# Fixed-point feed-forward: which engine reads the bank and fixes the number, and which makes the segment

## The chip, the cores and the metric

The kernel runs on one core of one Trainium2 chip. The metric is the device time of one execution in microseconds (us). Its engines run their own queues of instructions, in order, and meet through semaphores: PE (TensorE, matrix products into PSUM), DVE (VectorE), ACT (ScalarE), POOL (GpSimd) and SP (SyncE, which here issues most of the DMAs).

## The reference, cut to what matters

The model has two layers, each with gated cross-attention and a gated feed-forward, on x of 16 batches x 100 positions x 256 channels. The change lies in the last piece, layer 1's feed-forward, whose numbers are rounded to multiples of 1/256 at every step and whose GELU is a chord between 33 exact points, 0.25 apart:

```python
def float2fix(x, mantissa_bits):
    s = jnp.float32(2.0 ** mantissa_bits)
    q = jnp.round(x * s) / s
    return x + jax.lax.stop_gradient(q - x)

def pwlin_gelu_basic(x, mantissa_bits_in, mantissa_bits_out):
    xq = float2fix(x, mantissa_bits_in)
    y = jnp.interp(xq, _PWL_X, _PWL_Y)          # 33 points of the exact GELU on [-4, 4]
    y = jnp.where(xq > 4.0, xq, jnp.where(xq < -4.0, jnp.float32(0.0), y))
    return float2fix(y, mantissa_bits_out)

h = jnp.einsum('bsd,df->bsf', x, w1) + b1       # 256 -> 1024
h = float2fix(h, 8); h = pwlin_gelu_basic(h, 8, 8); h = float2fix(h, 8)
out = jnp.einsum('bsf,fd->bsd', h, w2) + b2     # 1024 -> 256
return float2fix(out, 8)
...
x = x + jnp.tanh(g_ffn[1]) * _L1_ffn_ref(_layernorm(x, axis=-1), ...)
```

## The kernel before

Four stages follow each other: layer 0's attention, its routed experts, layer 1's attention, and the fixed-point feed-forward, which takes the last 110 us. No scheduler is at work: each engine's function writes its instructions in the order in which they run, and semaphores with counted waits join them.

The feed-forward takes the batches in four quads (q) of four batches, 400 columns; each quad has eight tiles (f) of 128 of the 1024 hidden rows. Tile number k = 8q + f runs from 0 to 31. For tile k:

- PE's `hidden_tile(k)` (L1009) puts the first product into one of two PSUM banks of `rows_ps`. For k >= 2 it waits until the bank's last reader, tile k - 2's, is done (L1005).
- ACT's `add_bias(k)` (L705) reads the bank, adds the bias and writes `raw`; `fix(k)` (L713) adds the constant ROUND, 1.5 x 2^23 / 256, so that float32's own rounding leaves a multiple of 1/256: `fixed`.
- DVE's `segment(k)` (L1605) takes ROUND + SEG/2 off again and adds SEG_ROUND, 1.5 x 2^23 x 0.25, so that the sum is rounded to a multiple of 0.25: `seg`, the left end of the chord.
- ACT's `segment_ends(k)` (L721) runs Gelu twice, at the left and the right end: `g0`, `g1`. POOL (L497) subtracts them: the chord's rise.
- DVE's `offset(k)` (L1613), `rise(k)` (L1620), `make_chord(k)` (L1626) and `fix_hidden(k)` (L1634) put the chord together and round it into `hidden`.
- PE's `output_tiles(k)` (L1024) accumulates the second product over a quad's eight tiles.

PE's loop runs hidden_tile(k), then output_tiles(k - 4); in rounds 4 to 6 a `turn_group` (L995, 16 products that turn the normalised rows of four batches) stands between the two, and in round 6 of each quad from the second on `turn_outputs` (L1038) turns the finished quad. hidden_tile(0) and (1) run earlier, inside the attention's last steps. DVE's loop runs, in round k: segment(k), fix_hidden(k-2), rise(k-1), in every quad from the second on at f = 4 two `fix_sum` (L1641), offset(k), in round 0 `invert(7)`, in rounds 0 to 2 a `normalise_group` (L1227, four batches, whose third one waits for the first of these turn_groups), make_chord(k-1), and at f = 6 and 7 one `add_final` (L1646, adds to x out of PSUM). ACT's loop runs one tile ahead of DVE with add_bias and fix: add_bias(0), fix(0), then in round k add_bias(k+1), fix(k+1), in round 0 `root(7)` (L504, the square roots for three normalise_groups, whose table has to be loaded, and Gelu's after it), segment_ends(k), and in rounds 2 to 4 a `read_group` (L642) that takes a turn_group's result. `read_sum` (L732) reads a quad's sums.

All these SBUF tiles are cut out of one tensor, so the rows of the trace show most of them as expert_w, and names such as fixed and seg are told apart by their lines. The rings raw, fixed, seg, g0, g1 and chord have three buffers each (DEEP).

## Time and profile before

| what | value |
|---|---|
| median of 3 runs | 939.67 us (938.64 to 942.64) |
| the profiled execution | 942.33 us |
| its span, first to last instruction | 940.3 us |
| mean granted TensorE clock in it | 0.963 |
| busy in the span: PE, DVE, ACT, POOL | 884.1, 648.2, 463.2, 91.4 us |
| the chain that ended last, by engine | PE 68%, DVE 18%, ACT 5%, issue 4%, DMA 3% |

A row of the timeline gives the start and the length in us, the engine, the line, the operation, the tile written and the tiles read, partitions x columns, how many instructions are merged (x2), and in brackets how long the engine stood idle before and what ended that. An instruction's length includes the time it is held up after it was issued. A following one may start before the listed end, so steps are best read from start to start. PEld is PE's weight load, which runs beside its products.

### The profile page before, as it was taken

The numbers are of one execution on the slowest core, as the hardware profiler recorded it, in microseconds if no ns is written. First come the engines' busy times: TensorE is split into PE (matmuls) and PEld (weight loads), VectorE is DVE, ScalarE is ACT, GpSimd is POOL, SyncE is SP. The second block draws the span as 40 slices with busy tenths as digits, with TensorE's granted clock in tenths as the row PEclk, the third lists the DMA queues.
The fourth block names the chain that finished last, engine by engine and source line by source line (L and its number), as shares of the span: only waits on it lengthen the run. The fifth ranks groups of instructions, "written<-read, shape, count | busy, mean of one in ns | idle before, by whom it ended". The sixth has DMA issues, their size and how long they took to land.

```text
span 940.3 us, 22316 instructions
## 1 busy us (share of the span) xinstructions
PE 884.1 (94%) x8507; PEld 635.6 (68%) x8507; DVE 648.2 (69%) x1626; ACT 463.2 (49%) x974; POOL 91.4 (10%) x73
## 2 busy tenths in 40 slices
PE   5799999999998999999999989999999999879996
PEld 4366666667567988988888746666666665545553
DVE  4769999889962433233234567898888886468997
ACT  3356576757544221111122327566665574468884
POOL 1100110010100000000000001001001000014442
PEclk9789999999988999999999979999999998899999
DMA  6767777676745434444342574565754543000001
GB/s 155 150 145 160 152 163 149 139 149 150 152 123 165 176 135 164 147 138 175 137 139 102 99 149 79 108 140 113 166 107 83 117 79 62 2 1 1 18 18 35
DMA packets 106711, 109.20 MB, mean 116 GB/s; under 512 B 22735, under 2 KB 98059, under 8 KB 106507
## 3 DMA queue, kind: packets, MB, share of 16 engines
q1 hardware_dynamic: 103291, 105.84, 46.5%
q10 hardware_dynamic: 3316, 1.95, 0.8%
q8 instruction: 69, 1.13, 0.5%
q14 instruction: 35, 0.29, 0.1%
HBM read 60.32 MB, written 1.64 MB: 66 GB/s over the span
## 4 chain that ended last, share of the span: by engine, by line
PE 68%; DVE 18%; ACT 5%; issue 4%; DMA 3%; SPq 0%; POOL 0%; DVEq 0%; ACTq 0%
PE st_ps L979 11%; PE rows_ps L885 8%; PE st_ps L901 7%; PE st_ps L964 6%; PE rows_ps L964 6%; PE o_ps L918 5%; DVE rowmax L1332 4%; PE st_ps L771 3%; PE st_ps L775 3%; PE o_ps L829 3%; PE a_ps L837 3%; DMA stack<-mT 2%; DVE expert_w L1605 2%; PE a_ps L868 2%; DVE expert_w L1626 2%
## 5 line engine op out<-in xcount | busy, mean ns | idle before, releaser
L1332 DVE TENSOR_REDUCE rowmax<-rows_ps 100x1 f32<-100x361 f32 x512 | 247.6, 525 | 59.7 <-PE rows_ps L885 59.1
L575 ACT ACTIVATE probs<-st_ps 128x400 f32<-128x400 f32 (+1 forms) x384 | 165.4, 511 | 112.3 <-PE st_ps L901 111.9
L885 PE MATMUL rows_ps<-stack 96*128 96x361 bf16 x512 | 135.9, 335 | 15.9 <-DVE rowmax L1332 9.1
L492 POOL TENSOR_TENSOR parts<-krest,parts 128x722 bf16<-128x722 f32 x32 | 47.5, 1483 | 728.4 <-ACT parts L548 728.4
L979 PE MATMUL st_ps<-expert_w,stack 128*100 x512 | 116.0, 379 | 0.0
L901 PE MATMUL st_ps<-stack 99*128 99x100 bf16 x1536 | 99.5, 215 | 6.9 <-DMA stack<-mT 5.3
L901 PEld LDWEIGHTS st_ps<-stack 99*128 99x128 bf16 x1536 | 87.3, 102 | 26.1 <-DMA stack<-mT 6.8
L885 PEld LDWEIGHTS rows_ps<-stack 96*128 96x128 bf16 x512 | 42.1, 101 | 92.2 <-DVE rowmax L1332 41.5
L648 ACT ACTIVATE stack<-stack 128x800 f32<-128x800 f32 x32 | 27.9, 870 | 143.1 <-DVE stack L1400 143.1
L979 PEld LDWEIGHTS st_ps<-expert_w,stack 128*100 128x100 f32 x512 | 83.0, 167 | 22.5 <-issue 0.5
L918 PE MATMUL o_ps<-probs,v 128*32 128x100 f32 (+1 forms) x3072 | 93.3, 260 | 0.0
L918 PEld LDWEIGHTS o_ps<-probs,v 128*32 128x32 f32 (+1 forms) x3072 | 67.6, 113 | 13.4 <-ACT probs L575 5.7
L511 ACT ACTIVATE v<-st_ps 128x256 f32<-128x256 f32 (+1 forms) x96 | 33.5, 382 | 58.7 <-PE st_ps L775 58.7
L771 PE MATMUL st_ps<-wv,ctxT 128*128 128x256 f32 (+1 forms) x192 | 57.3, 409 | 0.8 <-DVE x L1424 0.8
L1424 DVE SCALAR_TENSOR_TENSOR x<-st_ps,weight_all,x 100x256 f32<-100x256 f32 x32 | 15.5, 484 | 56.7 <-PE st_ps L979 56.4
L497 POOL TENSOR_TENSOR expert_w<-expert_w 128x400 f32<-128x400 f32 x32 | 42.5, 1328 | 110.2 <-ACT expert_w L721 110.2
L1009 PE MATMUL rows_ps<-xnT_all,expert_w 128*128 128x400 f32 x128 | 49.6, 512 | 1.4 <-ACT expert_w L705 1.4
L548 ACT ACTIVATE parts<-krest 128x1444 bf16<-128x1444 f32 x32 | 45.5, 1421 | 10.7 <-DVE krest L1277 6.3
L775 PE MATMUL st_ps<-wv,ctxT 64*128 64x256 f32 (+1 forms) x192 | 46.7, 445 | 0.0
L837 PE MATMUL a_ps<-ctxT,wk 128*128 128x361 f32 x128 | 45.7, 480 | 0.0
L721 ACT ACTIVATE expert_w<-expert_w,gelu_bias 128x400 f32<-128x400 f32 x64 | 36.6, 619 | 16.9 <-DVE expert_w L1605 16.9
L1400 DVE TENSOR_TENSOR stack<-rows_ps,eb 128x800 f32<-128x800 f32 x16 | 15.9, 991 | 42.2 <-PE rows_ps L964 41.1
(166 smaller groups left out, 1343.9 us busy)
## 6 DMA issues: line engine op xcount, KB each, us to landing
stack<-parts SPq DMA_DIRECT2D x256, 172.9 KB, 4.4
stack<-in_e_w SPq DMA_DIRECT2D x21, 1024.0 KB, 5.0
parts<-in_e_w SPq DMA_DIRECT2D x11, 1024.0 KB, 5.1
expert_w<-in_e_w SPq DMA_DIRECT2D x16, 512.0 KB, 4.6
context<-in_ctx SPq DMA_DIRECT2D x32, 192.0 KB, 3.6
context<-in_ctx SPq DMA_DIRECT2D x32, 78.8 KB, 2.9
context<-in_ctx SPq DMA_DIRECT2D x32, 64.0 KB, 2.3
expert_w<-in_f_w SPq DMA_DIRECT2D x2, 1024.0 KB, 6.5
```

The lines of the kernel that those rows point to most:

```text
L492: pool.tensor_tensor(parts[n % 2][:, 5, :, S:SW], krest[:], parts[n % 2][:, 3, :, S:SW], ALU.subtract)\
L575: act.activation(probs[c % P_BUFS][0:rows, kt, :], st_ps[0:rows, kt, 0:CHUNK * S], ACT.Exp, scale=SCALE).then_inc(exp_done, 1)
L771: pe.matmul(st_ps[0:rows, kt, 0:C], ctxT[n % 2][:, 0, kt * KSTEP:kt * KSTEP + rows], wv[:, 0, :], start=True, stop=False)
L775: pe.matmul(st_ps[0:rows, kt, 0:C], ctxT[n % 2][half, 1, kt * KSTEP:kt * KSTEP + rows], wv[half, 1, :], start=False, stop=True).then_inc(v ...
L837: pe.matmul(a_ps[:, g, 0:SC], wk[:, 0, g * 128:(g + 1) * 128], ctxT[n % 2][:, 0, :], start=True, stop=False)
L885: pe.matmul(rows_ps[:, j, 0:SC], stack[r][0:SROWS, of_head(h, 0, 128)], stack[r][0:SROWS, of_head(h, S, SC)], start=True, stop=True).then_ ...
L901: last = pe.matmul(st_ps[:, kt, j * S:(j + 1) * S], stack[r][:, of_head(h, S + kt * KSTEP, 128)], stack[r][:, of_head(h, 0, S)], start=Tru ...
L918: last = pe.matmul(o_ps[j * VW:(j + 1) * VW, c * S:(c + 1) * S], v[n % 2][0:rows, kt, at:at + VW], probs[c % P_BUFS][0:rows, kt, j * S:(j ...
L964: last = pe.matmul(h_ps[j][:, half, (f % 4) * S:(f % 4 + 1) * S], w1[r][:, g, f * 128:(f + 1) * 128], xnT_all[:, g, b, 0:S], start=(g == 0 ...
L979: last = pe.matmul(y_ps, act_hid[j][:, f, :], w2[:, f, e, :], start=(f == 0), stop=(f == FT - 1))
L1009: last = pe.matmul(rows_ps[:, f % H_BANKS, 0:N], f_w1[:, g, f * 128:(f + 1) * 128], xnT_all[:, g, QUAD * q:QUAD * (q + 1), 0:S], start=(g ...
L1332: dve.tensor_reduce(rowmax[:, h:h + 1], rows_ps[0:S, j, 0:SC], AX.X, ALU.max)\
```

## The change

DVE's `segment(k)` becomes `fix_input(k)`: it reads the PSUM bank itself, adds the bias and a constant, ROUND - SEG/2, in one operation, and writes `fixed`. ACT's add_bias and fix go, and `segment(k)` is now ACT's: one addition of SEG_ROUND - ROUND. ACT no longer runs a tile ahead; its round k is read_sum where one is due, segment(k), in round 0 root(7), segment_ends(k). `raw` and its semaphore go. PE's hidden_tile(k) waits for fix_input(k - 2), where it waited for add_bias(k - 2). fix_input(k) waits for the first product of its tile and for segment(k - 3), and rise's constant takes up the SEG/2.

```diff
                 for b in range(B, 2 * B + 2):
                     step(1, b)
 
-                def add_bias(k):
-                    f, p = k % FT, k % DEEP
-                    act.wait_ge(fh_made, k + 1)
-                    act.activation(raw[p], rows_ps[:, f % H_BANKS, 0:N], ACT.Identity, bias=fb1[:, f:f + 1])\
-                        .then_inc(raw_made, 1)
-
-                def fix(k):
+                def segment(k):
                     p = k % DEEP
-                    act.wait_ge(raw_made, k + 1)
+                    act.wait_ge(fixed_made, k + 1)
                     if k >= DEEP:
                         act.wait_ge(offset_made, k - DEEP + 1)
-                    act.activation(fixed[p], raw[p], ACT.Identity, bias=round_bias[:]).then_inc(fixed_made, 1)
+                    act.activation(seg[p], fixed[p], ACT.Identity, bias=round_bias[:]).then_inc(seg_made, 1)
 
                 def segment_ends(k):
                     p = k % DEEP
...
 
                 act.wait_ge(biases_made, 2)
                 act.wait_ge(consts, 4)
-                add_bias(0)
-                fix(0)
                 for k in range(TILES):
-                    if k >= FT + LAG - 1 and (k + 1) % FT == LAG:
+                    if k >= FT + LAG and k % FT == LAG:
                         for g in range(G):
-                            read_sum((k + 1) // FT - 1, g)
-                    if k + 1 < TILES:
-                        add_bias(k + 1)
-                        fix(k + 1)
+                            read_sum(k // FT - 1, g)
+                    segment(k)
                     if k == 0:
                         root(7)
                     segment_ends(k)
...
                         pe.wait_ge(ffn_in, 16 * 3)
                         pe.wait_ge(rows_read, NH * 2 * B)
                     if k >= H_BANKS:
-                        pe.wait_ge(raw_made, k - H_BANKS + 1)
+                        pe.wait_ge(fixed_made, k - H_BANKS + 1)
                     if f == 0 and q >= 1:
                         pe.wait_ge(xg_read, 2 * (3 + q))
                     for g in range(G):
...
                 dve.memset(ones[:], 1.0).then_inc(consts, 1)
                 dve.memset(gelu_bias[:, 0:1], -SEG_ROUND).then_inc(consts, 1)
                 dve.memset(gelu_bias[:, 1:2], SEG - SEG_ROUND).then_inc(consts, 1)
-                dve.memset(round_bias[:], ROUND).then_inc(consts, 1)
+                dve.memset(round_bias[:], SEG_ROUND - ROUND).then_inc(consts, 1)
 
                 def x_stats(batches):
                     for b in range(batches.start, batches.stop):
...
                     add_to_x(2 * B - 1, piece)
                 add_eps(7, x_steps, 4 * 2 * B)
 
-                def segment(k):
-                    p = k % DEEP
-                    dve.wait_ge(fixed_made, k + 1)
+                def fix_input(k):
+                    f, p = k % FT, k % DEEP
+                    dve.wait_ge(fh_made, k + 1)
                     if k >= DEEP:
-                        dve.wait_ge(ends_made, 2 * (k - DEEP + 1))
-                    dve.tensor_scalar(seg[p], fixed[p], ROUND + SEG / 2, SEG_ROUND, ALU.subtract, ALU.add)\
-                        .then_inc(seg_made, 1)
+                        dve.wait_ge(seg_made, k - DEEP + 1)
+                    dve.tensor_scalar(fixed[p], rows_ps[:, f % H_BANKS, 0:N], fb1[:, f:f + 1], ROUND - SEG / 2,
+                                      ALU.add, ALU.add).then_inc(fixed_made, 1)
 
                 def offset(k):
                     p = k % DEEP
...
                     p = k % DEEP
                     dve.wait_ge(offset_made, k + 1)
                     dve.wait_ge(rise_made, k + 1)
-                    dve.scalar_tensor_tensor(out=chord[p], in0=chord[p], scalar=ROUND, in1=g1[p],
+                    dve.scalar_tensor_tensor(out=chord[p], in0=chord[p], scalar=ROUND - SEG / 2, in1=g1[p],
                                              op0=ALU.add, op1=ALU.mult).then_inc(risen, 1)
 
                 def make_chord(k):
...
                 for k in range(TILES + 2):
                     q, f = k // FT, k % FT
                     if k < TILES:
-                        segment(k)
+                        fix_input(k)
                     if 2 <= k:
                         fix_hidden(k - 2)
                     if 1 <= k <= TILES:
```

ACT at the start of the feed-forward, before: the two additions of tiles 0 and 1 (L705, L713), then root(7) with the load of its table (L504) and the load for Gelu (L721).

```order
L705 ACTIVATE expert_w<-rows_ps,fb 128x400 [waits fh_made,consts,biases_made]
L713 ACTIVATE expert_w<-expert_w,round_bias 128x400 [waits raw_made]
L705 ACTIVATE expert_w<-rows_ps,fb 128x400 [waits fh_made]
L713 ACTIVATE expert_w<-expert_w,round_bias 128x400 [waits raw_made]
L504 ACT_TABLE_LOAD
L504 ACTIVATE rstd<-rstd 100x12 [waits eps_added]
L721 ACT_TABLE_LOAD
L721 ACTIVATE expert_w<-expert_w,gelu_bias 128x400 [waits seg_made]
L721 ACTIVATE expert_w<-expert_w,gelu_bias 128x400
```

After: segment(0) is L706, root(7) L503, Gelu L714.

```order
L706 ACTIVATE expert_w<-expert_w,round_bias 128x400 [waits fixed_made,consts,biases_made]
L503 ACT_TABLE_LOAD
L503 ACTIVATE rstd<-rstd 100x12 [waits eps_added]
L714 ACT_TABLE_LOAD
L714 ACTIVATE expert_w<-expert_w,gelu_bias 128x400 [waits seg_made]
L714 ACTIVATE expert_w<-expert_w,gelu_bias 128x400
L706 ACTIVATE expert_w<-expert_w,round_bias 128x400 [waits fixed_made]
L714 ACTIVATE expert_w<-expert_w,gelu_bias 128x400 [waits seg_made]
L714 ACTIVATE expert_w<-expert_w,gelu_bias 128x400
```

The wait for the first product is gone from ACT; a wait for DVE's fixed_made stands in front of both table loads.

DVE in rounds 1 and 2, before: L1605 is segment, L1620 rise, L1613 offset, L1227 normalise_group, L1626 make_chord, L1634 fix_hidden.

```order
L1605 TENSOR_SCALAR expert_w<-expert_w 128x400 [waits fixed_made]
L1620 SCALAR_TENSOR_TENSOR expert_w<-expert_w 128x400 [waits rise_made,offset_made]
L1613 SCALAR_TENSOR_TENSOR expert_w<-expert_w 128x400 [waits seg_made]
L1227 TENSOR_SCALAR parts<-x,mv,rstd 100x256 [waits xg_turned,rstd_made]
L1227 TENSOR_SCALAR parts<-x,mv,rstd 100x256 x3
L1626 SCALAR_TENSOR_TENSOR expert_w<-expert_w 128x400 [waits risen]
L1605 TENSOR_SCALAR expert_w<-expert_w 128x400 [waits fixed_made]
L1634 TENSOR_SCALAR expert_w<-expert_w 128x400 [waits chord_made]
```

After, in the same place: L1594 is fix_input, L1609 rise, L1602 offset, L1216 normalise_group, L1615 make_chord, L1623 fix_hidden.

```order
L1594 TENSOR_SCALAR expert_w<-rows_ps,fb 128x400 [waits fh_made]
L1609 SCALAR_TENSOR_TENSOR expert_w<-expert_w 128x400 [waits rise_made,offset_made]
L1602 SCALAR_TENSOR_TENSOR expert_w<-expert_w 128x400 [waits seg_made]
L1216 TENSOR_SCALAR parts<-x,mv,rstd 100x256 [waits xg_turned,rstd_made]
L1216 TENSOR_SCALAR parts<-x,mv,rstd 100x256 x3
L1615 SCALAR_TENSOR_TENSOR expert_w<-expert_w 128x400 [waits risen]
L1594 TENSOR_SCALAR expert_w<-rows_ps,fb 128x400 [waits fh_made]
L1623 TENSOR_SCALAR expert_w<-expert_w 128x400 [waits chord_made]
```

The order of DVE's own steps is the same; what reads the bank, and so what frees it for PE, now stands behind the normalise_group and make_chord of the round before.

## Rows read from the trace of the kernel before

**Rows 1.** Busy time by stretch: us, then each engine's (instructions), PEclk, DMA.
```profile
856.00:880.00 24.00, 24.00 (x78) 13.32 (x77) 24.00 (x44) 19.66 (x36) 10.96 (x9) 1.00 0.00 0
```
**Rows 2.** Timeline of one steady tile, DVE, POOL and ACT.
```profile
859.16 0.56 DVE L1626 SCALAR_TENSOR_TENSOR expert_w<-expert_w 128x400 f32<-128x400 f32 x1
859.26 1.36 POOL L497 TENSOR_TENSOR expert_w<-expert_w 128x400 f32<-128x400 f32 x1 [1.49 <-ACT expert_w L721]
859.65 1.20 DVE L1605 TENSOR_SCALAR expert_w<-expert_w 128x400 f32<-128x400 f32 x1
...
860.77 0.35 DVE L1634 TENSOR_SCALAR expert_w<-expert_w 128x400 f32<-128x400 f32 x1
860.88 1.15 ACT L721 ACTIVATE expert_w<-expert_w,gelu_bias 128x400 f32<-128x400 f32 x2 [0.51 <-DVE expert_w L1605]
861.04 0.56 DVE L1620 SCALAR_TENSOR_TENSOR expert_w<-expert_w 128x400 f32<-128x400 f32 x1
...
862.01 0.56 DVE L1626 SCALAR_TENSOR_TENSOR expert_w<-expert_w 128x400 f32<-128x400 f32 x1
```
**Rows 3.** Timeline, PE's weight loads between which its products lie.
```profile
857.24 1.20 PEld L1009 LDWEIGHTS rows_ps<-xnT_all,expert_w 128*128 128x128 f32 x4
...
859.92 1.20 PEld L1009 LDWEIGHTS rows_ps<-xnT_all,expert_w 128*128 128x128 f32 x4
...
873.70 0.13 PEld L1038 LDWEIGHTS st_ps<-ident,expert_w 128*100 128x100 f32 x1
...
874.80 0.97 PEld L1009 LDWEIGHTS rows_ps<-xnT_all,expert_w 128*128 128x128 f32 x4
```
**Rows 4.** Waits from 800 us on: who for whom, us in total, times, longest.
```profile
PEld a_ps L1024 <- DVE expert_w L1634: 11.3, 16, 1.9
```
**Rows 5.** Groups by shape, 829 to 941: busy us, mean ns, idle before.
```profile
L713 ACT ACTIVATE expert_w<-expert_w,round_bias 128x400 f32<-128x400 f32 x32 | 20.1, 629 | 1.0
...
L1302 DVE TENSOR_TENSOR expert_w<-a_ps,expert_w 100x256 f32<-100x256 f32 x1 | 0.4, 424 | 2.7 <-PE a_ps L868 2.7
```
**Rows 6.** Timeline, an operation that reads PSUM while POOL works.
```profile
926.54 1.36 POOL L497 TENSOR_TENSOR expert_w<-expert_w 128x400 f32<-128x400 f32 x1 [1.49 <-ACT expert_w L721]
926.93 0.74 DVE L1646 SCALAR_TENSOR_TENSOR x<-st_ps,tg,x 100x512 f32<-100x512 f32 x1
```
**Rows 7.** Timeline of the feed-forward's start.
```profile
832.23 1.28 ACT L504 ACT_TABLE_LOAD   x1
...
833.50 0.36 DVE L1605 TENSOR_SCALAR expert_w<-expert_w 128x400 f32<-128x400 f32 x1
...
833.85 1.28 ACT L721 ACT_TABLE_LOAD   x1
...
834.64 1.38 DVE L1227 TENSOR_SCALAR parts<-x,mv,rstd 100x256 f32<-100x256 f32 x4
835.15 1.15 ACT L721 ACTIVATE expert_w<-expert_w,gelu_bias 128x400 f32<-128x400 f32 x2
...
836.83 1.61 PE L1009 MATMUL rows_ps<-xnT_all,expert_w 128*128 128x400 f32 x4 [1.37 <-ACT expert_w L705]
...
838.27 1.93 PE L995 MATMUL a_ps<-turn,parts 100*128 100x101 f32 x16
...
841.11 0.35 DVE L1605 TENSOR_SCALAR expert_w<-expert_w 128x400 f32<-128x400 f32 x1
...
843.25 1.51 PE L1009 MATMUL rows_ps<-xnT_all,expert_w 128*128 128x400 f32 x4
```
**Rows 8.** Busy time by stretch around the start.
```profile
828.00:830.00 2.00, 0.42 (x3) 0.23 (x3) 0.79 (x4) 0.66 (x3) 0.00 (x0) 1.00 0.00 0
...
831.00:832.00 1.00, 1.00 (x4) 0.58 (x3) 0.42 (x1) 0.97 (x3) 0.00 (x0) 0.50 0.00 0
```
**Rows 9.** Timeline of the last tile on DVE.
```profile
927.60 0.53 DVE L1605 TENSOR_SCALAR expert_w<-expert_w 128x400 f32<-128x400 f32 x1
...
932.10 0.37 DVE L1634 TENSOR_SCALAR expert_w<-expert_w 128x400 f32<-128x400 f32 x1
```

More of the change, by code:

```diff
@@ L171, in flamingo_kernel @@
         PAIRS = QUAD // 2
-        f_w1, f_w2, wo1, bo1, oT, biased, raw, fixed, seg, g0, g1, chord, hidden, sums, y = carve(
-            (G * F, FT * C, G * C, C, G * S, C) + 6 * (DEEP * N,) + (RING_H * N, G * N, G * N))
+        f_w1, f_w2, wo1, bo1, oT, biased, fixed, seg, g0, g1, chord, hidden, sums, y = carve(
+            (G * F, FT * C, G * C, C, G * S, C) + 5 * (DEEP * N,) + (RING_H * N, G * N, G * N))
         f_w1 = f_w1.rearrange("p (g n) -> p g n", g=G)
@@ L181, in several @@
             return [piece[:, i * size:(i + 1) * size] for i in range(count)]
-        raw, fixed, seg, g0, g1, chord = [several(piece, DEEP, N) for piece in (raw, fixed, seg, g0, g1, chord)]
+        fixed, seg, g0, g1, chord = [several(piece, DEEP, N) for piece in (fixed, seg, g0, g1, chord)]
         hidden = several(hidden, RING_H, N)
@@ L293, in flamingo_kernel @@
         fh_made = sem("fh_made")
-        raw_made = sem("raw_made")
         fixed_made = sem("fixed_made")
```

## The prediction

> **What bounds the kernel now.** The change touches only the fixed-point feed-forward, the last 110 us of the span, so I read the busy time by stretch first, then the timeline of one tile. From 856 to 880 us DVE is busy all 24.00 us and ACT 19.66, at a granted clock of 1.00, which is 2.4 GHz [rows 1]. One tile takes from L1626 at 859.16 to L1626 at 862.01, 2.85 us [rows 2]. DVE has five operations in it. From start to start, L1626 takes 0.49, L1634 0.27, and L1620 with L1613 0.97 (861.04 to 862.01), but L1605 takes 1.12 (859.65 to 860.77). L1605 has the same shape as L1634, so some 0.28 is its own and 0.84 is a stall. It ends just after POOL's subtraction, which starts at 859.26 and lasts 1.36 [rows 2]: while POOL works, a DVE operation that lives in SBUF alone stands still. So 2.01 of DVE work plus 0.84 behind POOL is the cycle.
>
> PE is close behind. Between two L1009 groups that wait for nothing, 857.24 and 859.92, lie 2.68 us for one tile's two products, 1.34 each, and turning a finished quad takes 1.10 (873.70 to 874.80) [rows 3]. PE's idle time in this stretch is mostly waiting for L1634: 11.3 us in 16 waits for one of the two accumulators [rows 4]. For a quad of eight tiles PE needs 8 x 2.68 + 1.10 = 22.5 us, and DVE takes 8 x 2.85 + 0.56 (two fix_sums of L1634's shape, 0.28 each) = 23.4. So whatever is taken from DVE, PE lets through only 0.9 us per quad; there are four quads.
>
> **The steady state, part by part.** ACT loses L705 and L713, and gains one addition like L713, 0.63 [rows 5]. ACT had idle time, so this buys nothing by itself. DVE loses L1605 (0.28 of issue time and the 0.84 stall) and gains fix_input, which reads the PSUM bank. Its price is bounded by 0.35 (L1634, 400 columns, all in SBUF [rows 2]) and 0.60 (between L1302, 256 columns from PSUM in 0.42 [rows 5], and L1646, 512 from PSUM in 0.74 [rows 6], by columns). I take 0.57, the nearest row being L1626 with its 400 columns in 0.56; 0.50 from start to start.
>
> Does it stall behind POOL? L1646, which reads PSUM, starts at 926.93, inside POOL's operation of 926.54 to 927.90, and ends at 927.67, before POOL does [rows 6]. So fix_input should run while POOL holds DVE's other operations up. Where POOL's operation falls then decides. After fix_input(k) starts: 0.57, then segment on ACT 0.63, both gelus 1.15, and three hand-overs of some 0.03 (L1605 ends at 860.85, the gelu starts at 860.88 [rows 2]), so POOL asks at some +2.45. Without a stall DVE reaches the start of make_chord some 2.1 after the same point (0.84 until fix_hidden may go, then 0.27 + 0.97) and ends it at 2.65. POOL therefore asks during make_chord, gets its turn at the end of it, and its 0.84 covers fix_input's 0.50. Cycle: 0.49 + 0.84 + 0.27 + 0.97 = 2.57, below PE's 2.68. In tiles with add_final (two per quad from the second on) its 0.67 (926.93 to 927.60 [rows 6, 9]) and 0.50 exceed the 0.84 by 0.33, so DVE needs some 8 x 2.57 + 0.56 + 0.66 = 21.8 per quad, up to 0.84 more where fix_sum shifts POOL's turn. PE's 22.5 becomes the bound, with little to spare.
>
> **The start, which costs.** Before, ACT took the first two banks while DVE was still finishing attention: by 832.23 it was already loading the square root's table, and root(7) only waited for its input. The load for Gelu came at 833.85, gelu(0) at 835.15 [rows 7]. Now segment(0) stands ahead of root(7) and waits for fix_input(0), which DVE reaches where L1605(0) stood, 833.50 [rows 7]. So: fix_input(0) ends 834.07, segment(0) 834.73, the square root's load 836.01, root 836.23, Gelu's load 837.52, gelu(0) at 837.54, 2.4 us later than 835.15. Each load counts 1.28, and gelu(0) followed 0.02 after the load [rows 7].
>
> Behind this, DVE's rise(0), the second normalise_group and make_chord(0) slide by the same 2.4, so fix_input(2) starts at 841.11 + 2.4 = 843.5, where L1605(2) stood at 841.11 [rows 7]. And now PE waits for it. hidden_tile(4) used to wait for ACT's add_bias(2) and ran at 836.83, with turn_group following at 838.27 and done at 840.20, 3.37 after 836.83 [rows 7]. Now hidden_tile(4) waits for fix_input(2): 844.13, and turn_group is done at 847.50. The third normalise_group needs that turn_group and stands in DVE's queue ahead of make_chord(1) and fix_input(3): 847.55 + 1.4 (the first one's 1.38, without POOL [rows 7]) + 0.49 gives fix_input(3) at 849.4, ending 849.95, and hidden_tile(5) waits for it: 850.0 against 843.25 before [rows 7]. **The start is 6.8 us late.**
>
> To this comes the clock. Before, after a stretch with PE busy 0.42 of 2 us (828 to 830), the granted clock fell to 0.50, that is 1.2 GHz, by 831 [rows 8]. In the new start hidden_tile(2) waits for fix_input(0), 834.1, and hidden_tile(3) for fix_input(1), 838.4, which follows root, invert and a normalise_group; PE has two tiles of work in the 10 us up to 844.1. If hidden_tile(4) and its turn_group run at half the clock, their 3.37 us double. I take half of that, 1.7, with ends 0 and 3.4.
>
> **The sum.** From hidden_tile(5) PE runs without a gap if DVE keeps up. Up to the end of hidden_tile(31) it has 27 hidden tiles and 26 output tiles of 1.34, two turn_groups of 2.0 and three turned quads of 1.10: 71.0 + 4.0 + 3.3 = 78.3, so it ends at 928.3, and the last matmul's data some 0.25 later. fix_input(31) starts at 928.6; where L1605(31) started is 927.60 [rows 9]. From there to the last fix_hidden it was 4.5 us (932.10 [rows 9]). Now fix_input 0.50, the rest of the 0.84, the remaining operations with add_final and one POOL turn make 4.6, the same. So: late by 1.0 + 0.1 from PE's count, + 0.5 (0 to 1.2) for a DVE that does not quite follow in the add_final and fix_sum tiles, + 1.7 for the clock: **+3.3 us**. The profiled execution took 942.33 with a span of 940.3; it would become 945.6. The median of the runs is 939.67, 2.66 below that execution, and the difference is put on it: **943.0 us**, +0.35%. With all ends it is +1.1 to +5.7, 940.8 to 945.4.
>
> One price can be read otherwise. The Trainium skill (ScalarE: Activation LUTs, What ACT_TABLE_LOAD costs) puts some 1.38 us of emptying behind each load of 1.28. Two loads are new on the path, and by the page the sum would be +2.8 higher, 945.8. The trace shows 0.02 between load and gelu, and the measurement decides.
>
> **The rivals.**
> (a) *Slower, POOL's turn does not fall on fix_input.* If POOL asks before make_chord starts, or fix_input stalls as L1605 did, each tile costs 0.50 + 1.73 + 0.84 = 3.07, and a quad 8 x 3.07 + 0.56 = 25.1 where PE needs 22.5. Some three and a quarter quads run at this pace: 3.25 x 2.6 = 8.5 on top of the forecast, 951.5 us. It decides at 2.1 us: fix_input to POOL's request in less than that. For it: the margin to 2.45 is only 0.35. Against it: L1646's run beside POOL.
> (b) *Faster, the start slides by the table loads alone.* If PE's wait for fix_input(2) and the group behind it were covered, so that hidden_tile(5) came only 2.4 late, at 845.65, PE's 78.3 would end at 924.0, and with the same 0.25 and 0.5 fix_input(31) would start at 924.7, 2.9 earlier than L1605(31): 936.8 us. For it: PE waits there before too (1.37 ahead of 836.83 [rows 7]). Against it: the order of DVE and PE leaves no way round.
> (c) *A table load keeps ACT twice as long.* Twice 1.28 more on the start: 945.6 us. The 0.02 above speaks against it.
>
> **How the numbers follow.** The forecast has a chance of 0.72, (a) 0.13, (b) 0.12, (c) 0.03. A measurement of this kernel tells about 0.5% from no change, that is 4.7 us: below 935.0 or above 944.4. Of the forecast's 0.72 I put 0.22 above 944.4 (clock and DVE ends together) and none below 935.0; (a) and (c) are slower; (b) is a third faster, the rest no change. Faster 0.04, same 0.58, slower 0.38. The range goes from 937.0, which takes in half of (b), to 947.5, which leaves out (a).
>
> **What would show it.** Right: gelu(0) near 837.5, hidden_tile(5) near 850, a steady tile of 2.68 with PE without a wait and DVE with short ones for PE, fix_input at 0.57 beside POOL, fix_hidden stalled by about 0.3. Wrong: fix_input of 1.2 us (a), a steady tile of 3.0 (a), or hidden_tile(5) before 847 (b).

## The result, and the profile after

The kernel before took 939.15 us in the median of 4 runs (937.70 to 942.64) and the changed one 948.35 us of 4 (943.77 to 950.35): a ratio of 1.0093, 95% interval 1.0064 to 1.0122 (worked out over all the runs; the two medians alone would give 1.0098). It is slower, by 9.2 us between the medians, and above the forecast range, which ended at 947.5.

The profiled execution of the changed kernel took 943.77 us with a span of 941.9, only 1.6 above the span of before. Spans do not show the change well, though: the three stages ahead run the same instructions in both kernels, and their end wanders by several us from one execution to the next. I therefore measure everything from one landmark, the last instruction ahead of the feed-forward on DVE, add_eps(7) (833.42 us before, 827.13 after):

```profile
833.42 0.17 DVE L1185 TENSOR_SCALAR rstd<-mv 100x12 f32<-100x12 f32 x1
```

From there to the end it is 106.88 us before and 114.77 after, +7.9. "The stage" below means this stretch, and "at +4.3" means 4.3 us after add_eps(7).

First the start, which answers to [rows 7]: the timeline of the changed kernel, in the same columns. L1594 is fix_input, L706 segment, L503 root(7), L714 Gelu, L998 hidden_tile, L984 turn_group, L1216 normalise_group.

```profile
827.13 0.17 DVE L1174 TENSOR_SCALAR rstd<-mv 100x12 f32<-100x12 f32 x1
827.21 0.63 DVE L1594 TENSOR_SCALAR expert_w<-rows_ps,fb 128x400 f32<-128x400 f32 x1
...
828.60 1.28 ACT L503 ACT_TABLE_LOAD   x1
...
830.12 1.28 ACT L714 ACT_TABLE_LOAD   x1
...
831.42 1.15 ACT L714 ACTIVATE expert_w<-expert_w,gelu_bias 128x400 f32<-128x400 f32 x2
...
837.26 0.62 DVE L1594 TENSOR_SCALAR expert_w<-rows_ps,fb 128x400 f32<-128x400 f32 x1
...
837.93 1.93 PE L998 MATMUL rows_ps<-xnT_all,expert_w 128*128 128x400 f32 x4 [2.51 <-DVE expert_w L1594]
...
839.66 3.57 PE L984 MATMUL a_ps<-turn,parts 100*128 100x101 f32 x16
...
843.35 1.38 DVE L1216 TENSOR_SCALAR parts<-x,mv,rstd 100x256 f32<-100x256 f32 x4 [4.19 <-PE a_ps L984]
...
845.13 0.63 DVE L1594 TENSOR_SCALAR expert_w<-rows_ps,fb 128x400 f32<-128x400 f32 x1
...
845.81 1.65 PE L998 MATMUL rows_ps<-xnT_all,expert_w 128*128 128x400 f32 x4
```

The root's table load now begins after add_eps(7), where it began 1.2 us ahead of it. gelu(0) comes at +4.29 (before +1.73). hidden_tile(4) (837.93) waits for fix_input(2) and starts at +10.80, 7.4 us later than before, fix_input(3) stands behind a normalise_group that waits 4.19 us for turn_group, and hidden_tile(5) follows at +18.68, where it was at +9.83.

turn_group took 3.57 us, where it took 1.93 [rows 7]. The busy time by stretch, which answers to [rows 8] (the last three numbers are granted clock, DMA share, GB/s), shows why:

```profile
827.00:833.00 6.00, 3.65 (x5) 1.68 (x6) 3.54 (x10) 4.99 (x7) 0.36 (x1) 0.50 0.00 1
...
839.00:845.00 6.00, 6.00 (x21) 4.71 (x20) 1.81 (x6) 1.63 (x4) 1.03 (x1) 0.51 0.00 1
```

PE had two tiles of work up to 837.93 and waited between them; in the six us around turn_group the clock granted was 0.51, that is 1.2 GHz.

The steady tile, against [rows 2] (L1615 is make_chord, L1623 fix_hidden, L1609 rise, L1602 offset):

```profile
861.14 0.56 DVE L1615 SCALAR_TENSOR_TENSOR expert_w<-expert_w 128x400 f32<-128x400 f32 x1
...
861.59 1.04 POOL L496 TENSOR_TENSOR expert_w<-expert_w 128x400 f32<-128x400 f32 x1 [1.57 <-ACT expert_w L714]
...
861.62 0.62 DVE L1594 TENSOR_SCALAR expert_w<-rows_ps,fb 128x400 f32<-128x400 f32 x1
862.17 0.69 DVE L1623 TENSOR_SCALAR expert_w<-expert_w 128x400 f32<-128x400 f32 x1
...
863.75 0.56 DVE L1615 SCALAR_TENSOR_TENSOR expert_w<-expert_w 128x400 f32<-128x400 f32 x1
```

It takes 2.61 us from make_chord to make_chord, 2.85 before. POOL's subtraction needs 1.04; fix_input, which reads PSUM, starts 0.03 into it and runs its 0.62 unhindered; fix_hidden behind it has 0.69 instead of 0.35, so 0.3 of the lock is left for it. This is the picture that was hoped for, but not in every round. Here is round 12, f = 4, the one that has the two fix_sums (L1630):

```profile
873.62 0.63 DVE L1630 TENSOR_SCALAR expert_w<-expert_w 128x400 f32<-128x400 f32 x2
...
874.17 0.56 DVE L1602 SCALAR_TENSOR_TENSOR expert_w<-expert_w 128x400 f32<-128x400 f32 x1
874.61 1.03 POOL L496 TENSOR_TENSOR expert_w<-expert_w 128x400 f32<-128x400 f32 x1 [1.62 <-ACT expert_w L714]
874.65 1.42 DVE L1615 SCALAR_TENSOR_TENSOR expert_w<-expert_w 128x400 f32<-128x400 f32 x1
...
875.99 0.62 DVE L1594 TENSOR_SCALAR expert_w<-rows_ps,fb 128x400 f32<-128x400 f32 x1
```

The fix_sums push offset and make_chord 0.56 back; POOL asks when it always does, goes first, and make_chord stands still: 1.42 instead of 0.57. The round, from fix_input to fix_input, lasts 4.00. All three quads that have such a round show it. From fix_sum to fix_sum a quad takes 23.14 and 23.15 us; before, 23.40 and 23.37.

The waits of the stretch from 846 to 928 us, the longest that concern PE and ACT (who for whom, us in total, times, longest), against [rows 4]:

```profile
ACT expert_w L706 <- DVE expert_w L1594: 24.5, 23, 2.1
PEld rows_ps L998 <- DVE expert_w L1594: 3.9, 7, 1.1
...
PEld a_ps L1013 <- DVE expert_w L1623: 0.9, 1, 0.9
```

PE's waits for fix_hidden are almost gone, but in their place it waits for fix_input. ACT, from which the change took work, waits 24.5 us for fix_input here. And the last tile, against [rows 9]:

```profile
928.12 0.62 DVE L1594 TENSOR_SCALAR expert_w<-rows_ps,fb 128x400 f32<-128x400 f32 x1
...
928.77 0.63 ACT L706 ACTIVATE expert_w<-expert_w,round_bias 128x400 f32<-128x400 f32 x1 [1.73 <-DVE expert_w L1594]
...
930.66 1.66 POOL L496 TENSOR_TENSOR expert_w<-expert_w 128x400 f32<-128x400 f32 x1 [2.24 <-ACT expert_w L714]
...
932.42 0.58 DVE L1609 SCALAR_TENSOR_TENSOR expert_w<-expert_w 128x400 f32<-128x400 f32 x1 [0.99 <-POOL expert_w L496]
...
933.64 0.37 DVE L1623 TENSOR_SCALAR expert_w<-expert_w 128x400 f32<-128x400 f32 x1
```

Here DVE has nothing else to do and the chain through ACT lies open: POOL asks 2.54 us after fix_input(31) starts, and rise waits 0.99 for it.

The stage, cut at the same four points:

| us | before | forecast | after |
|---|---|---|---|
| add_eps(7) to hidden_tile(5) | 9.83 | 18.3 | 18.68 |
| to the last read of a bank (L1605, fix_input, tile 31) | 84.35 | 79.1 | 82.31 |
| to the last fix_hidden | 4.50 | 4.6 | 5.52 |
| to the end | 8.20 | 8.2 | 8.26 |
| sum | 106.88 | 110.2 | 114.77 |

### The profile page after: what moved, and what is told of

Its sections match the earlier page's. It is cut to its first block, busy times and chain, and to the rows that moved or that the text cites. A ratio compares the mean times of both kernels' runs of the same rounds, so it can differ in the third digit from the quotient of the medians.

```text
span 941.9 us, 22284 instructions
## 1 busy us (share of the span) xinstructions
PE 883.5 (94%) x8507; PEld 635.1 (67%) x8507; DVE 649.0 (69%) x1626; ACT 448.2 (48%) x942; POOL 84.6 (9%) x73
## 4 chain that ended last, share of the span: by engine, by line
PE 70%; DVE 17%; ACT 5%; issue 4%; DMA 2%; POOL 0%; POOLq 0%; DVEq 0%; SPq 0%; ACTq 0%
PE st_ps L968 11%; PE rows_ps L874 8%; PE st_ps L890 7%; PE st_ps L953 6%; PE rows_ps L953 6%; PE o_ps L907 5%; DVE rowmax L1321 5%; PE o_ps L818 3%; PE a_ps L826 3%; PE st_ps L760 3%; PE st_ps L764 3%; PE a_ps L857 2%; PE a_ps L830 2%; ACT probs L574 2%; DVE mparts L1339 2%
## 5 line engine op out<-in xcount | busy, mean ns | idle before, releaser
L968 PEld LDWEIGHTS st_ps<-expert_w,stack 128*100 128x100 f32 x512 | 83.0, 167 | 22.5 <-issue 0.5
L998 PE MATMUL rows_ps<-xnT_all,expert_w 128*128 128x400 f32 x128 | 52.4, 534 | 6.8 <-DVE expert_w L1594 6.8
L496 POOL TENSOR_TENSOR expert_w<-expert_w 128x400 f32<-128x400 f32 x32 | 35.7, 1116 | 119.7 <-ACT expert_w L714 119.7
L998 PEld LDWEIGHTS rows_ps<-xnT_all,expert_w 128*128 128x128 f32 x128 | 24.3, 198 | 28.7 <-DVE expert_w L1594 13.3
```

Source lines behind the costliest of these rows:

```text
L968: last = pe.matmul(y_ps, act_hid[j][:, f, :], w2[:, f, e, :], start=(f == 0), stop=(f == FT - 1))
L998: last = pe.matmul(rows_ps[:, f % H_BANKS, 0:N], f_w1[:, g, f * 128:(f + 1) * 128], xnT_all[:, g, QUAD * q:QUAD * (q + 1), 0:S], start=(g ...
```

## The experiments

Two theories. **A**: the start is late because, on DVE's queue, the reads of the banks stand behind add_eps(7) and the normalise_groups, with the table loads and PE behind them. **B**: the steady state gives back only part of what was hoped for, because the fix_sum round lets POOL's lock fall on make_chord. The rivals (R1 to R7) are named in the expectations. Where a kernel has a single execution, the stage of its trace is compared; where it has several, they are set against executions of the kernel before that ran beside it.

**The changed kernel again.** Nothing is edited.

> The changed kernel as it is, once more beside the kernel before on this chip. The stage from add_eps(7) to the end was 7.9 us longer in the two profiles (114.8 against 106.9), which is 0.84% of 939; the earlier stages are the same program in both. If the stage is all of it, the ratio lies at 1.008; a ratio of 1.012 or more would leave some 3 us to be found in the earlier stages.

947.04 us in the median of 6 against 939.67 of 29: 1.0089 (1.0060 to 1.0117). The loss stands, and the 1.012 that would have put some 3 us into the earlier stages lies just outside the interval. The stage of this trace is 112.72, though, 2.05 less than in the first trace, and the rows of round 12 show where most of that is:

```profile
872.39 0.63 DVE L1630 TENSOR_SCALAR expert_w<-expert_w 128x400 f32<-128x400 f32 x2
872.94 0.56 DVE L1602 SCALAR_TENSOR_TENSOR expert_w<-expert_w 128x400 f32<-128x400 f32 x1
873.39 1.50 POOL L496 TENSOR_TENSOR expert_w<-expert_w 128x400 f32<-128x400 f32 x1 [1.63 <-ACT expert_w L714]
873.43 0.57 DVE L1615 SCALAR_TENSOR_TENSOR expert_w<-expert_w 128x400 f32<-128x400 f32 x1
```

The two starts are again some 0.04 apart, but here make_chord is through in 0.57 and POOL is the one that stands, 1.50 instead of 1.03. The quad takes 22.28 where it took 23.14. Two of the three fix_sum rounds went this way in this execution and none in the first: the same instructions, 0.85 us per quad, and which of the two it is hangs on a few hundredths of a us. In the traces, which have the starts to the nanosecond, these rounds and those of the kernel with root(7) first, further down, make nine: make_chord's start is 0.039, 0.044 and 0.047 us behind POOL's in the three where POOL stood, and 0.048 to 0.054 behind in the six where make_chord stood. The Trainium skill (SBUF — State Buffer, Who interferes with whom) has a rule for both pictures: a DVE operation with two inputs in SBUF contends with a GpSimd operation that reads SBUF, the contention is an exclusive lock in which the order of issue decides who stands, and a DVE operation with at most one SBUF input outside its two-port modes does not take part. The rows here agree on who takes part: make_chord (two inputs) stands 0.85 or makes POOL stand 0.47, and fix_input (a PSUM bank and a bias) has 0.62 beside POOL. The order of issue itself can't be read off them, since POOL's start is the earlier one in all nine rounds.

**The two fix_sums in rounds 3 and 4**, one each (B against R2).

```diff
-                        if f == LAG:
-                            for g in range(G):
-                                fix_sum(q - 1, g)
+                        if f in (LAG - 1, LAG):
+                            fix_sum(q - 1, f - LAG + 1)
```

On ACT, read_sum goes into the same two rounds.

> The changed kernel, with the two fix_sums of a quad in two rounds (f = 3 and f = 4, with ACT's read_sum ahead of each) where both stood in f = 4. Theory B (a round lengthened by 0.56 lets POOL ask before make_chord starts, and then make_chord stalls for 0.84 and the next fix_inputs run without POOL's cover): with 0.28 in a round POOL still asks while make_chord runs, no make_chord of 1.42 us is left, the quad's period falls from 23.15 to some 22.5, PE's own count, and the time from add_eps(7) to the end falls by some 2 us, to 112.8. Rival R2 (the quads are slow because fix_input takes 0.62 us on DVE, whatever POOL does): the period stays at 23.15 and the time at 114.8.

The stage is 112.18, no make_chord is over 1 us (3 in the changed kernel's first trace), and quads take 22.27 and 22.29. The round with one fix_sum:

```profile
896.58 0.36 DVE L1629 TENSOR_SCALAR expert_w<-expert_w 128x400 f32<-128x400 f32 x1
896.86 0.57 DVE L1601 SCALAR_TENSOR_TENSOR expert_w<-expert_w 128x400 f32<-128x400 f32 x1
897.34 0.57 DVE L1614 SCALAR_TENSOR_TENSOR expert_w<-expert_w 128x400 f32<-128x400 f32 x1
897.50 1.30 POOL L496 TENSOR_TENSOR expert_w<-expert_w 128x400 f32<-128x400 f32 x1 [1.55 <-ACT expert_w L714]
897.83 0.62 DVE L1593 TENSOR_SCALAR expert_w<-rows_ps,fb 128x400 f32<-128x400 f32 x1
```

make_chord now starts 0.16 ahead of POOL, which takes its turn behind it, beside fix_input. PE waits for no engine from 876 to 919 us. B holds, and R2 falls. The stage by itself would not show it, since the unedited kernel's second trace has 112.72; the rounds do. With both fix_sums in one round, make_chord stands in 12 of 15 such rounds (five traces: the changed kernel's two, root(7) first, and the two with reads ahead below); with them apart, in none of 9 (this trace and the two below). hidden_tile(5) stays at +18.70, so none of this touches the start.

**Both kernels without POOL's subtraction** (A against R3). Without g1 - g0, rise waits for the Gelus instead.

```diff
-                for k in range(TILES):
-                    p = k % DEEP
-                    pool.wait_ge(ends_made, 2 * (k + 1))
-                    pool.tensor_tensor(g1[p], g1[p], g0[p], ALU.subtract).then_inc(rise_made, 1)
...
-                    dve.wait_ge(rise_made, k + 1)
+                    dve.wait_ge(ends_made, 2 * (k + 1))
```

> The changed kernel without POOL's subtraction: g1 goes unsubtracted into rise, which waits for both gelus. Theory B: DVE has no stall left (fix_hidden 0.35, make_chord 0.56), a tile costs it 2.23 us, PE's 2.68 is the bound, a quad takes 22.5, and the stretch from hidden_tile(5) to fix_input(31) is 78.5 to 79 us where it was 82.3. The start keeps its late banks and loses only POOL's step of some 1.1 us. From add_eps(7) to the end: 114.8 - 3.5 - 1.1 - 1 (tail) = 109 us. Rival R2 (fix_input's own length): the period stays near 23.

> The kernel before without POOL's subtraction, in the same way. L1605 takes 0.35 everywhere, PE is the bound, a quad falls from 23.38 to 22.5. From add_eps(7) to the end: 106.9 less 3 x 0.9, less 1 or 2 us in the tail, which POOL's step also delays: 103 us. Theory A: the kernel without POOL's step shows the start alone, so the changed kernel without it stays 6 to 8 us longer than this one, all of it ahead of hidden_tile(5). Rival R3 (the changed kernel is slower because of POOL): the two come within 2 us of each other.

Stages of 107.34 (changed) and 100.02 (before), and quads of 22.3 to 22.4 in both: without the lock PE sets the pace of both, so the change has nothing to gain there. Still the changed kernel is 7.3 us behind. hidden_tile(5), the changed kernel first, with add_eps(7) at 833.46 and 833.38:

```profile
850.27 1.61 PE L994 MATMUL rows_ps<-xnT_all,expert_w 128*128 128x400 f32 x4 [1.21 <-DVE expert_w L1590]
```

```profile
841.48 0.50 PE L1005 MATMUL rows_ps<-xnT_all,expert_w 128*128 128x400 f32 x1
```

It comes at +16.81 against +8.10, 8.7 us later, of which 1.4 come back behind it. The start costs that much by itself: A holds, R3 falls. Without POOL's step the stage is 6.9 us shorter before and 7.4 after (5.4 against the changed kernel's second trace), so the change frees little or nothing of what POOL costs.

**root(7) ahead of segment(0)** (A against R1).

```diff
-                    segment(k)
                     if k == 0:
                         root(7)
+                    segment(k)
```

> The changed kernel, with root(7) ahead of segment(0) on ACT, so that the square root's table is loaded while ACT waits for fix_input(0); Gelu's load stays on the path. I read the time from add_eps(7), the last step of the attention on DVE, to the end of the span: 106.9 us in the kernel before, 114.8 in the changed one. Theory A (the start is a chain from fix_input(0) over segment(0), the loads, gelu(0), POOL, make_chord(0), fix_input(2) and hidden_tile(4) to hidden_tile(5)): gelu(0) starts some 1.5 us sooner, so does hidden_tile(5), and 113.3 us are left. Rival R1 (the late banks alone make the start long, the loads are hidden): 114.8 as before. Neither says anything of the quads' period, 23.15 us.

The stage is 114.43: between the two, and it decides nothing, the less as one of its three fix_sum rounds went the cheap way (a quad of 22.30), which alone is worth 0.85. The edit did not do what I meant by it, as ACT's row shows:

```profile
828.04 1.28 ACT L503 ACT_TABLE_LOAD   x1 [3.33 <-DVE rstd L1174]
```

The load still stood behind the wait for add_eps(7) (827.77 here) instead of being done ahead of it. gelu(0) came 0.7 earlier, at +3.61, but hidden_tile(5) at +19.14, 0.46 later: from hidden_tile(4) to hidden_tile(5) PE ran at a granted clock of 0.50 throughout.

**fix_input one tile ahead of DVE's loop** (A against R4).

```diff
+                fix_input(0)
                 for k in range(TILES + 2):
...
-                    if k < TILES:
-                        fix_input(k)
+                    if k + 1 < TILES:
+                        fix_input(k + 1)
```

> The changed kernel with fix_input one tile ahead on DVE: fix_input(0) first, then fix_input(k + 1) at the place where round k had fix_input(k). Everything else stands as it was, root(7) behind segment(0) too. Theory A (the start is long because the banks come free behind DVE's normalise_groups and make_chord): hidden_tile(3) no longer waits for a normalise_group, hidden_tile(4) starts at about 5 us after add_eps(7) instead of 10.8, hidden_tile(5) at about 10.5 instead of 18.7, and PE's clock stays at 1.00 for hidden_tile(4) and the first turn_group. The quads keep their 23.15, since POOL's turn is where it was. From add_eps(7) to the end: 114.8 - 8 = 106.8, level with the kernel before, and 0 +- 0.3% in the time. Rival R4 (the length of the start is the table loads' 2.4 us and gelu(0)'s lateness, the banks follow from it): hidden_tile(5) stays later than 14, the stage stays above 111 and the time 0.5% above the kernel before.

941.25 us of 10 against 939.67 of 29: 1.0027 (1.0002 to 1.0051), stage 110.35. That takes back some two thirds of the loss in the time, and 4.4 of the stage's 7.9 us. Neither forecast came: A had hidden_tile(5) at +10.5 and a stage of 106.8, R4 had it later than +14 and a stage above 111, and it came at +13.94. The place of the reads counts, but it is not the whole start. The first fix_sum, a landmark behind the start that all kernels share, is at +43.5, between the +46.5 of the changed kernel and the +39.5 of before. gelu(0) stays at +4.30, and ahead of hidden_tile(5) PE now waits 2.54 us for fix_hidden(0), the end of gelu(0)'s chain.

**All three edits together**: ahead, root first, fix_sums apart.

> The changed kernel with all three edits: fix_input one tile ahead, root(7) ahead of segment(0), the two fix_sums in two rounds. If the parts add up: 114.8 - 8 (banks) - 0.7 (root) - 2.6 (fix_sums, as measured alone) = 103.5 us from add_eps(7) to the end, 3.4 us less than the kernel before, a ratio of 0.9965. If one of them takes what another gives (PE is the bound in the quads as soon as the fix_sums are apart, 22.3 us), 104 to 106.

937.01 us of 12 against 939.67: 0.9981 (0.9959 to 1.0003), stage 107.13. The ratio's interval takes in what was expected (0.9965) and no change too. The stage is 3.6 above the 103.5 expected and above the 104 to 106 as well: the parts do not add up.

**The first two reads early**: fix_input(0) and (1) ahead of the attention's last add_to_x, where DVE waits for PE anyway, and then one tile ahead (A against R6).

```diff
                 read_out(2 * B - 1)
+                fix_input(0)
+                fix_input(1)
                 for piece in range(1, 5):
                     add_to_x(2 * B - 1, piece)
...
-                    if k < TILES:
-                        fix_input(k)
+                    if 1 <= k < TILES - 1:
+                        fix_input(k + 1)
```

> The changed kernel, but DVE fixes tiles 0 and 1 while it idles for the attention's last products (behind read_out, ahead of add_to_x and add_eps(7)), and from then on one tile ahead. Theory A: the start is late because the first read of a bank stands behind add_eps(7), so that ACT's segment(0), both table loads and PE's hidden_tile(2) wait for it. Then gelu(0) comes back to some 1.7 us after add_eps(7) (4.29 in the changed kernel), the second load with it, and the first round with a fix_sum to 39 to 41 us after add_eps(7) (46.5 in the changed kernel, 43.5 with the reads ahead alone, 39.5 before). The stage takes 106 to 107 us, the ratio to the kernel before is 0.998 to 1.001. Rival R6: what is late is DVE's added reads and PE's half clock, not their place. Then gelu(0) may come early, but the stage stays above 108.5 us and the ratio at 1.002 or more.

940.80 us of 12 against 939.34 of 29: 1.0016 (0.9989 to 1.0043); stage 107.69. The start of its timeline:

```profile
831.44 1.17 DVE L1589 TENSOR_SCALAR expert_w<-rows_ps,fb 128x400 f32<-128x400 f32 x2
...
832.83 1.28 ACT L503 ACT_TABLE_LOAD   x1
...
833.91 0.17 DVE L1174 TENSOR_SCALAR rstd<-mv 100x12 f32<-100x12 f32 x1
...
835.65 1.15 ACT L714 ACTIVATE expert_w<-expert_w,gelu_bias 128x400 f32<-128x400 f32 x2
...
838.57 1.40 POOL L496 TENSOR_TENSOR expert_w<-expert_w 128x400 f32<-128x400 f32 x1 [0.67 <-ACT expert_w L714]
...
839.00 2.81 DVE L1216 TENSOR_SCALAR parts<-x,mv,rstd 100x256 f32<-100x256 f32 x4
...
840.27 1.06 POOL L496 TENSOR_TENSOR expert_w<-expert_w 128x400 f32<-128x400 f32 x1 [0.30 <-ACT expert_w L714]
```

The load lies ahead of add_eps(7) again and gelu(0) is at +1.74, as before. The first fix_sum is at +40.95: of the 7.0 us by which the changed kernel had it late, 5.5 are back. That is A's number, and R6's 108.5 is not reached, though the stage is 0.7 above what A expected, and the ratio lies between A's 1.001 and R6's 1.002. Set beside the run above, 3.0 of the 7.0 us came back with the reads' place alone, where gelu(0) stayed late, and 2.6 more here, where gelu(0) is 2.6 sooner: the place of the reads and the lateness of gelu(0) both count. A part of the 1.4 that are left is to be seen: the second normalise_group takes 2.81, with two of POOL's subtractions beside it, where the kernel before needed 2.20 (838.50 to 840.70), with one.

**Early and apart.** The kernel above with the fix_sums in rounds 3 and 4.

> As the kernel with the first reads early, and the two fix_sums of a quad in rounds 3 and 4. Theory B: each quad loses 0.85 us where a fix_sum pair shifts POOL's turn, and 22.3 instead of 23.15 is to be had, 2.4 us in all: the stage takes 103.5 to 104.5 us and the ratio to the kernel before is 0.996 to 0.998, below the kernel before. Rival R2: with the reads one tile ahead the pair costs nothing more, the two kernels stand within 0.1% of each other.

938.28 us of 12 against 939.34: 1.0000 (0.9976 to 1.0024). A quad takes 22.37 instead of 23.17, as B has it, but the stage is 106.60 and not 104, and the ratio not below 1: its start had lost 1.5 us against the kernel above by the first fix_sum of round 4 (+42.47 against +40.95). The one fix_sum that now stands a round earlier is 0.28 of it. The rest is PE's clock in this execution: DVE's starts agree within 0.01 us up to make_chord(3) at +14.37, but behind the wait for fix_hidden(0) the granted clock is 0.50 from +10 to +14 (0.55 and 0.60 above), output_tiles(0) takes 3.03 us instead of 2.14 and hidden_tile(5) 2.87 instead of 2.71, and the turn_group for which ACT's read_group and segment(4) wait ends 1.27 later. What made the clock differ is open. The medians are 0.27% apart, within their intervals, so the times don't decide on R2 here.

**The subtraction on DVE instead of POOL**, in the kernel before (R5) and in the changed one with early reads (R7).

```diff
+                def subtract_ends(k):
+                    p = k % DEEP
+                    dve.wait_ge(ends_made, 2 * (k + 1))
+                    dve.tensor_tensor(g1[p], g1[p], g0[p], ALU.subtract).then_inc(rise_made, 1)
...
+                    if 1 <= k <= TILES:
+                        subtract_ends(k - 1)
                     if 2 <= k:
                         fix_hidden(k - 2)
```

> The kernel before with POOL's subtraction g1 - g0 on DVE, ahead of fix_hidden; POOL does nothing in this stage. Theory B says that POOL's operation of 1.03 costs DVE 0.84 of stall for each tile and the chain 1.1 us; DVE's own subtraction costs 0.49. A tile then takes DVE 2.01 + 0.49 = 2.50, below PE's 2.68, so a quad falls from 23.38 to PE's 22.3, and the start and the tail lose a POOL step each. From add_eps(7) to the end: 106.9 - 3 x 1.0 - 1 - 1 = 101.9 us, a ratio of 0.995. Rival R5 (DVE is the bound by the number of its operations, so one more costs 0.49 a tile): 32 x 0.49 more, 122 us.

> As the kernel with the first reads early, and g1 - g0 on DVE instead of POOL. Theory A+B: without POOL's lock DVE needs some 2.2 us for a tile and PE's 22.3 per quad bounds it, as it does the kernel before with the same subtraction on DVE, so that the change is worth nothing there: the stage takes 101.5 to 103 us, ratio 0.994 to 0.996. Rival R7: taking work from ACT and 0.5 us of DVE's per tile pays once POOL is out of the way: stage 100.5 us or less, ratio 0.993 or less.

The kernel before with it: 934.08 us of 12 against 939.67 of 29, 0.9949 (0.9927 to 0.9972), stage 102.64. It beats both kernels, and R5 falls: 0.48 of DVE's own time per tile is cheaper than a lock of 0.84. The changed kernel with it: 937.63 of 12 against 939.34, 0.9990 (0.9969 to 1.0010), stage 106.79. Both theory and rival missed here. My expectation had added up DVE's tile wrongly (it left a half us operation out); the row of one quad in each, the kernel before first, shows the right sum:

```profile
865.34:887.70 22.36, 22.36 (x73) 12.97 (x72) 21.93 (x53) 18.86 (x35) 0.00 (x0) 1.00 0.06 19
```

```profile
863.70:887.66 23.96, 23.49 (x75) 12.78 (x74) 23.96 (x53) 15.17 (x27) 0.00 (x0) 1.00 0.06 17
```

With segment on DVE the six operations of a tile take 2.49, below PE's 2.68, and DVE has 0.43 us left in the quad. With fix_input they take 2.76, above it: DVE is busy all 23.96, and PE waits. The two operations, by their groups' means (the first from the kernel before with the edit, the second from the changed one):

```profile
L1601 DVE TENSOR_SCALAR expert_w<-expert_w 128x400 f32<-128x400 f32 x32 | 11.8, 370 | 1.1 <-ACT expert_w L709 1.1
```

```profile
L1585 DVE TENSOR_SCALAR expert_w<-rows_ps,fb 128x400 f32<-128x400 f32 x30 | 18.7, 624 | 0.2 <-PE rows_ps L994 0.2
```

624 ns against 370 (0.55 and 0.28 from start to start): this is the plain price of the change for DVE, 0.27 us in each tile. In the kernels with POOL it hides in the lock.

## Why the prediction was wrong

**The start: right.** Forecast 6.8 us late and 1.7 for the clock, so hidden_tile(5) at +18.3; it came at +18.68. The 1.7 was the middle between no half clock and half clock throughout, so that it fits is in part luck: with root(7) first, the way from hidden_tile(4) to hidden_tile(5) took 8.98 us, here 7.88. The steps hold one by one: gelu(0) at +4.29 (4.12), hidden_tile(4) at +10.80 (10.71), and from there to turn_group's end 5.3 us where 3.37 plus half of 3.37 was taken (5.1). Without POOL's lock in either kernel the two starts lie 8.7 apart as well. Gelu started 0.02 behind its table load again (830.12 plus 1.28, then 831.42), so the 1.38 us of emptying that the Trainium skill (ScalarE: Activation LUTs, What ACT_TABLE_LOAD costs) adds to each load are not seen in these rows.

**The steady state: right mechanism, a term too small.** fix_input does run beside POOL, and the tile of 2.57 is there (2.57 to 2.61); rival (a) did not come. Its price was taken as 0.57, bounded by 0.60, and is 0.62. The step that failed is the quad's sum for DVE, "21.8 per quad, up to 0.84 more where fix_sum shifts POOL's turn", and the term that I made of it, "+ 0.5 (0 to 1.2) for a DVE that does not quite follow". The 0.84 was in the text and then nearly left out of the sum. The rounds of one quad, from fix_input(12) to fix_input(20), are 4.00, 2.30, 3.55, 2.95, 2.30, 2.88, 2.57 and 2.61, together 23.16 instead of 21.8, and DVE does not stand idle in any of them: 0.85 is the lock on make_chord, and some 0.5 is what the rounds with add_final and those beside them take over the 0.66 that the sum had for them. The 0.84 alone would have made 22.6, hardly more than PE's 22.5; it was the two together that went past PE. PE's bound itself was right: 22.3 to 22.4 wherever DVE has room (22.5 said). With the fix_sums apart DVE needs 22.3 too, so the 0.5 costs nothing there and the lock is the whole loss: three quads at 0.85, 2.6 us. The stretch to fix_input(31) takes 82.3 where 79.1 was forecast, and 79.7 with the fix_sums apart, which lies inside the term's 0 to 1.2. The prediction's own figures had the order, too: POOL asks at 2.45, and two fix_sums put make_chord's start from 2.1 to 2.66. Measured, the two starts stood some 0.04 us apart, and the second execution (80.6 for the stretch) shows that it goes either way, so the term was worth its whole price times a chance.

**The tail: a term left out.** "fix_input 0.50, the rest of the 0.84, the remaining operations with add_final and one POOL turn make 4.6". It is 5.52. The text had worked out that POOL asks 2.45 after fix_input; before it was 929.38 - 927.60 = 1.78 after L1605:

```profile
929.38 1.36 POOL L497 TENSOR_TENSOR expert_w<-expert_w 128x400 f32<-128x400 f32 x1 [1.49 <-ACT expert_w L721]
```

In the steady state other work covers that. For the last tile none does, and the 0.76 more (2.54 against 1.78) and 0.3 more of POOL's own time (1.66 against 1.36) go straight to the end.

**Rivals (b) and (c)** did not come: hidden_tile(5) slid by 8.9 us, not by the 2.4 of the table loads, and the loads took 1.28 each.

The errors of the four terms are +0.4, +3.2, +0.9 and +0.1, together 4.6, which leads from the forecast's stage of 110.2 to 114.8. The medians differ by 1.3 us more than the stages of the two traces do (9.2 against 7.9). Only one execution of each is traced there, so whether that rest lies in the stage or ahead of it stays open.

## What to carry to other kernels

When a read that frees a buffer moves to another engine, go through that engine's queue at the start and at the end of the stage, not only through the steady tile: here 2 us less in the steady state stood against 9 us at the start, because the read got behind a wait that the old engine did not have. A term that hangs on which of two engines asks first, within a tenth of a us, is worth its full price times its chance in the sum, and times the number of rounds. And before work is moved onto an engine that is held up by a lock, take the lock away first: moving the subtraction off POOL gave 0.5% where the change cost 0.9%. With the lock gone, the moved read brought nothing either: its 0.27 us per tile put DVE above PE.

## What the hardware showed that I had not expected

The lock between DVE and POOL falls either way in the same program: with starts some 0.04 us apart make_chord stood 0.85 in one execution, and POOL 0.47 in another, and in nine such rounds the side changes between 0.047 and 0.048 us. The same subtraction of 128 x 400 numbers costs 1.03 to 1.04 us on POOL undisturbed and 0.56 to 0.58 on DVE, 0.48 to 0.49 from start to start, so the engine that was relieved of it paid more, 0.84, in standing still.
